# A graph network on one core: the stores of the running maxima issued by POOL between its gathers, 24 steps behind them

## The chip, the core and the metric

The kernel runs on one core of a Trainium2 chip. The core has TensorE (PE, matrix products), VectorE (DVE), ScalarE (ACT), GpSimd (POOL) and SyncE (SP), which run their own streams of instructions and wait for each other by semaphores, and 16 DMA engines that all of them share. SP and ACT issue transfers on hardware queues (q1, q10), POOL on a software queue (q0), for which it makes the descriptors itself. The metric is the time of the whole kernel on the device, in microseconds; less is better.

## What is computed

There are 6250 nodes with 256 features and 100000 edges, sorted by their destination `dst`. Three times, a value is gathered for each edge and the maximum is taken over the edges of each destination. Cut to what matters, with weights renamed:

```python
# round 0: one graph convolution, then a normalization
theta_x = (x[dst] - x[src]) @ theta_w.T + theta_b
e = relu(theta_x + x[src] @ phi_w.T + phi_b)
x = layernorm(x + where_finite(segment_max(e, dst), 0))
# rounds 1 and 2: messages with edge features he
hv = x @ W_in + b_in
for W, b in ((W_u0, b_u0), (W_u1, b_u1)):
    m = relu(concatenate([hv[src], he]) @ W + b)
    msg = segment_max(m, dst)
    hv = where(has_in, msg + hv, hv)
x = layernorm(x + relu(hv @ W_ro + b_ro))
```

## The kernel before

**Tiling.** Each of the 128 partitions owns 784 edges in a row (`STEPS`), so step `t` handles 128 edges, one a partition. A round first writes a table of one row of 256 floats a node to HBM, then goes through the 784 steps, and then turns the results into the next round's table. There are three rounds (`ROUNDS`).

**A step.** POOL gathers the 128 rows that the edges of step `t` name, 1 KB each, with one indirect transfer into one of the 48 slots of `gath` (`G`, line 520). In round 0 VectorE works on the slot itself; in rounds 1 and 2 TensorE adds the product with the edge features to it, two steps at a time (lines 705 and 708, four banks), and VectorE works on the sum. VectorE's instruction of line 338 writes the running maximum of the step into `hist`, a ring of 40 slots (`H`): it keeps the maximum of the step before it if the destination is the same, and starts anew if not. `state_done` counts these steps.

**The stores.** The running maxima of eight steps (`SC`) are one chunk; there are 98 chunks a round (`CHUNKS`). SP stores a chunk to the HBM tensor `runs` as soon as its eight states are there (`store_runs`, lines 432 to 437): 128 partitions with 8 KB each, 1 MB. `stored` counts these transfers for each of the five parts of the ring (`NS`), and VectorE waits for it before it writes over a part (line 330). SP issues in the order in which the code stands: all 98 stores of a round, then, in rounds 0 and 2, the loads of `x` for the normalization (line 453), which wait for the last state of round 0 or for the last sum of round 2.

**Behind the steps.** When all stores have landed, POOL reads one row a partition (line 529), VectorE joins maxima that go on from one partition to the next (line 352), POOL writes them back (line 532), and then it adds the row at each node's last edge to `hv_sb` with 49 indirect transfers (line 546), from which TensorE, ScalarE and VectorE make the next table.

**What sets the order.** Everything is written by hand; there is no scheduler. POOL's stream of a round is 784 gathers, each second one with a wait: in round 0, and in the first 48 steps of round 1, for the state 48 steps back, later for TensorE's sum of that pair, both so that a slot is free.

Of the kernel before, what the change touches and what calls it, by code (L numbers as in the profile page):

```python
# [15 lines left out]
SC = 8  # L16
CHUNKS = STEPS // SC
NS = H // SC
HC = 8
HE_CHUNKS = STEPS // HC  # L20
NHE = 4
BANKS = 4
TILES = -(-NODES // P)
GT = 7
# [13 lines left out]
def gnn_kernel(nc, a):  # L38
# [5 lines left out]
    runs_by_part = runs[0:SLOTS, :].rearrange("(p t) f -> p t f", p=P)  # L44
# [5 lines left out]
    with ctx:  # L50
        def sb(name, shape, dt=f32):
            return ctx.enter_context(nc.sbuf_tensor(name, shape, dt))
# [6 lines left out]
        hist = sb("hist", [P, H, D])  # L59
        he_sb = sb("he_sb", [P, NHE, HC // 2 * P])  # L60
        src_sb = sb("src_sb", [P, STEPS], i32)
# [67 lines left out]

        edge_ps = ctx.enter_context(nc.psum_tensor("edge_ps", [P, BANKS, 2 * D], f32))  # L130
        side_ps = ctx.enter_context(nc.psum_tensor("side_ps", [P, 4, 2 * D], f32))
# [18 lines left out]
        gathered = [sem(f"gathered{q}") for q in range(G // 2)]  # L150
        he_loaded = [sem(f"he_loaded{c}") for c in range(NHE)]
        pair_summed = sem("pair_summed")
        state_done = sem("state_done")
        stored = [sem(f"stored{c}") for c in range(NS)]
# [48 lines left out]
        def _(dve):  # L203
# [119 lines left out]
            def edge_maxima(r):  # L323
                fresh = lift if r == 0 else keep
                for t in range(STEPS):
# [9 lines left out]
                    if s > 0:  # L335
                        dve.wait_ge(state_done, s)
                    edges = gath[:, s % G, :] if r == 0 else edge_ps[:, (s // 2) % BANKS, (s % 2) * D:(s % 2 + 1) * D]
                    V.scalar_tensor_tensor(hist[:, s % H, :], hist[:, (s - 1) % H, :], fresh[:, t:t + 1], edges,  # L338
# [78 lines left out]
        @block.sync  # L417
        def _(sp):
            for to, of in conv_loads:
                sp.dma_start(to, of).then_inc(conv_loaded, 16)  # L420
            sp.wait_ge(cleared, CLEARS)
            for to, of in weight_loads:
                with nc.allow_non_contiguous_dma("small layouts"):
                    sp.dma_start(to, of).then_inc(w_loaded, 16)  # L424

            def write_table(r, g):
                for k, end in tile_pairs:
                    sp.wait_ge(product_out, (r * GROUPS + g) * GT + end)
                    sp.dma_start(tables[r][(g * GT + k) * P:(g * GT + end) * P, :].rearrange("(k p) f -> p k f", p=P),
                                 hist[:, GT + k:GT + end, :]).then_inc(staged_written, 16)  # L430

            def store_runs(r):
                for c in range(CHUNKS):
                    n = r * CHUNKS + c
                    sp.wait_ge(state_done, (n + 1) * SC)
                    at = n % NS * SC
                    sp.dma_start(runs_by_part[:, c * SC:(c + 1) * SC, :], hist[:, at:at + SC, :]).then_inc(stored[n % NS], 16)

            def load_x(n, g):

                if n == 0 and g == 0:
                    sp.wait_ge(state_done, STEPS)
                if n == 1 and g == 0:
                    sp.wait_ge(pair_summed, (ROUNDS - 1) * PAIRS)
                    sp.wait_ge(x1_kept, 16 * GROUPS)
                if g >= X_BUFS:
                    sp.wait_ge(norm_step, NORM_STEPS * (n * GROUPS + g - X_BUFS) + 2 * GT)
                to = gath[:, X_AT + g % X_BUFS * GT:X_AT + (g % X_BUFS + 1) * GT, :]
                if n == 0:
                    of = a["x"][g * GT * P:(g + 1) * GT * P, :].rearrange("(k p) f -> p k f", p=P)  # L450
                else:
                    of = x1[:, g * GT * D:(g + 1) * GT * D].rearrange("p (k f) -> p k f", f=D)
                sp.dma_start(to, of).then_inc(x_landed[g % X_BUFS], 16)

            def write_x1(g):
                sp.wait_ge(normed, (g + 1) * GT)
                sp.dma_start(x1[:, g * GT * D:(g + 1) * GT * D],
                             gath[:, GT:2 * GT, :].rearrange("p k f -> p (k f)")).then_inc(x1_kept, 16)

            def write_x1T(g):  # L460
                sp.wait_ge(turned_out, (g + 1) * GT)
                sp.dma_start(x1T[:, g * GT * D:(g + 1) * GT * D],
                             hist[:, 0:GT, :].rearrange("p k f -> p (k f)")).then_inc(x1T_written, 16)

            def write_out(g, k, end, rows):
                sp.wait_ge(normed, (GROUPS + g) * GT + end)
                sp.dma_start(a["out"][(g * GT + k) * P:(g * GT + end) * P, :].rearrange("(k p) f -> p k f", p=P)
                             if rows == P else a["out"][NODES - rows:NODES, :],
                             gath[:, GT + k:GT + end, :] if rows == P else normal[k][0:rows, :]).then_inc(staged_written, 16)

            for g in range(GROUPS):
                write_table(0, g)
            sp.wait_ge(setup_step, setup_at["none rows"])
            sp.dma_start(runs[NONE_LOW:NONE_ZERO + 1, :].rearrange("a f -> (a f)").unsqueeze(0),
                         none_rows.rearrange("p a f -> p (a f)")).then_inc(none_written, 16)
            store_runs(0)
            for g in range(X_BUFS):
                load_x(0, g)
            for g in range(GROUPS):
                write_x1(g)  # L480
                if g + X_BUFS < GROUPS:
                    load_x(0, g + X_BUFS)
                write_x1T(g)
                write_table(1, g)
            store_runs(1)
            for g in range(GROUPS):
                write_table(2, g)
            store_runs(2)
            for g in range(X_BUFS):
                load_x(1, g)  # L490
            for g in range(GROUPS):
                if g + X_BUFS < GROUPS:
                    load_x(1, g + X_BUFS)
                for k, end in tile_pairs:
                    last = g == GROUPS - 1 and end == GT
                    write_out(g, k, end, NODES - (TILES - 1) * P if last else P)
            sp.wait_ge(staged_written, WRITES * GROUPS * (ROUNDS + 1))

        @block.gpsimd
        def _(pool):  # L500
# [5 lines left out]
            for g in range(GROUPS):  # L506
                if g >= XT_BUFS:
                    pool.wait_ge(product, (g - XT_BUFS + 1) * GT)
                at = g % XT_BUFS * GT
                pool.dma_start(gath[:, at:at + GT, :].rearrange("p k f -> p (k f)"),  # L510
                               a["xT"][:, g * GT * D:(g + 1) * GT * D]).then_inc(xT_landed[g % XT_BUFS], 16)

            def gather_edges(r):
                for t in range(STEPS):
                    s = r * STEPS + t
                    if s % 2 == 0 and G <= s < STEPS + G:
                        pool.wait_ge(state_done, s - G + 2)
                    elif s % 2 == 0 and s >= G:
                        pool.wait_ge(pair_summed, (s - G) // 2 - PAIRS + 1)
                    pool.indirect_dma_start(gath[:, s % G, :], None, tables[r],  # L520
                                            bass.IndirectOffsetOnAxis(src_sb[:, t:t + 1], 0)
                                            ).then_inc(gathered[s % G // 2], 16)

            def join_partitions(r):
                for n in range((r + 1) * CHUNKS - NS, (r + 1) * CHUNKS):
                    pool.wait_ge(stored[n % NS], 16 * (n // NS + 1))
                if r == 0:
                    pool.wait_ge(setup_step, setup_at["rows to fix"])
                pool.indirect_dma_start(fix_rows[:, :], None, runs[0:SLOTS, :],
                                        bass.IndirectOffsetOnAxis(fix_from[:, 0:1], 0)).then_inc(fix_read, 16)  # L530
                pool.wait_ge(fix_joined, r + 1)
                pool.indirect_dma_start(runs, bass.IndirectOffsetOnAxis(fix_to[:, 0:1], 0), fix_rows[:, :],
                                        None).then_inc(fix_written, 16)
# [29 lines left out]
        def _(act):  # L563
# [8 lines left out]
            def load_he(r, c):  # L572
                n = (r - 1) * HE_CHUNKS + c
                if n >= NHE:
                    act.wait_ge(pair_summed, (n - NHE + 1) * HC // 2)
                act.dma_start(he_sb[:, n % NHE, :], a["he"][:, c * HC // 2 * P:(c + 1) * HC // 2 * P]
                              ).then_inc(he_loaded[n % NHE], 16)

# [78 lines left out]
        def _(pe):  # L657
# [35 lines left out]
            def messages(r):  # L693
                for p in range(PAIRS):
                    q = r * PAIRS + p
                    bank = edge_ps[:, q % BANKS, :]
                    if r > 0:
# [112 lines left out]
```

## Time and profile before

| | us |
|---|---|
| median of 3 runs | 3439.11 (3436.63 to 3442.66) |
| the profiled execution | 3440.92 |
| its span, first to last instruction | 3439.3 |
| busy: PE, DVE, ACT, POOL | 2027.4, 1453.2, 148.7, 2477.3 |
| 2352 gathers of line 520: busy, idle ahead of them | 2239.0, 793.8 |
| 294 stores: issue to landing, median | 5.1 |
| mean traffic of the DMA engines | 222 GB/s |

The profile shows one execution. An engine's busy time is the sum of its instructions; a POOL instruction that issues a transfer is busy while it makes the descriptors, and the transfer itself runs later on the DMA engines. "Issue" as the cause of idle time means that nothing in the profile held the engine. The parts of the profile used here are the list of queues, the chain of work that ended last, the groups of instructions by line, the waits, the order in time of an engine's instructions, and windows, which sum the busy time of each engine over a stretch.

### The profile page before, as it was taken

What the parts mean: (1) busy time and instruction counts of PE and PEld (TensorE: products, weight loads), DVE (VectorE), ACT (ScalarE), POOL (GpSimd) and SP (SyncE); (2) the same over time, 40 slices, a digit from 0 to 9 for tenths busy, and PEclk for the clock granted to TensorE, in tenths of its full rate; (3) what the DMA queues carried; (4) which work ended last, traced back from release to release, by engine and by line L of the source; (5) the groups of instructions that cost most, each with busy time, mean ns of one, the idle gap of its engine ahead of it and who ended that gap; (6) DMA issues with size and microseconds to landing.
All of it is one profiled execution on the core that took longest, in us unless ns stands there. A gap on an engine that the chain in (4) does not pass through costs nothing.

```text
span 3439.3 us, 19202 instructions
## 1 busy us (share of the span) xinstructions
PE 2027.4 (59%) x5026; PEld 952.8 (28%) x5026; DVE 1453.2 (42%) x3561; ACT 148.7 (4%) x352; POOL 2477.3 (72%) x2518
## 2 busy tenths in 40 slices
PE   5222212222221777787877778567777777777756
PEld 5111111111110533333333333253223222222224
DVE  2555555555554533333433333223333333333325
ACT  1000000000000200000000000030000000000012
POOL 0777777777776667777777777677777777777765
PEclk8555555555555899999999999899999999999979
DMA  5566666666666967776776777566676666767757
GB/s 196 194 219 207 219 210 218 209 217 211 220 208 195 295 223 248 241 242 236 246 248 236 247 241 242 170 138 225 229 242 229 240 238 231 242 228 242 237 155 168
DMA packets 260441, 763.80 MB, mean 222 GB/s; under 512 B 52675, under 2 KB 118317, under 8 KB 222702
## 3 DMA queue, kind: packets, MB, share of 16 engines
q0 software_dynamic: 135360, 334.92, 33.6%
q1 hardware_dynamic: 82638, 363.42, 27.8%
q10 hardware_dynamic: 42336, 64.24, 6.4%
q8 instruction: 41, 0.67, 0.1%
q14 instruction: 66, 0.54, 0.0%
HBM read 415.19 MB, written 347.19 MB: 222 GB/s over the span
## 4 chain that ended last, share of the span: by engine, by line
POOL 51%; DMA 20%; issue 17%; PE 7%; DVE 4%; SPq 1%; ACT 0%; POOLq 0%; DVEq 0%; ACTq 0%
POOL gath L520 46%; DMA gath<-table,src_sb 17%; POOL hv_sb L546 5%; PE edge_ps L708 4%; DVE hist L338 3%; PE edge_ps L662 2%; PE edge_ps L705 1%; DMA x1T<-hist 1%; SPq L424 1%; DMA runs<-hist 0%; DMA table<-hist 0%; DMA hv_sb<-runs,end_low 0%; DMA hv_sb<-runs,end_zero 0%; PE side_ps L733 0%; DMA runs<-fix_rows,fix_to 0%
## 5 line engine op out<-in xcount | busy, mean ns | idle before, releaser
L520 POOL DMA_INDIRECT gath<-table,src_sb x2352 | 2239.0, 952 | 793.8 <-issue 652.4
L338 DVE SCALAR_TENSOR_TENSOR hist<-hist,keep,edge_ps 128x256 f32<-128x256 f32 x1568 | 753.3, 480 | 1238.8 <-PE edge_ps L708 1192.8
L708 PE MATMUL edge_ps<-gath,ident 128*128 128x512 f32 x1568 | 868.4, 636 | 442.0 <-DMA gath<-table,src_sb 441.6
L705 PE MATMUL edge_ps<-w_e,he_sb 128*128 128x512 f32 x1568 | 828.3, 611 | 1.0 <-DVE hist L397 0.5
L671 PE MATMUL side_ps<-dst_f,onehot 128*128 128x512 f32 x200 | 147.8, 893 | 761.5 <-DVE onehot L258 761.5
L338 DVE SCALAR_TENSOR_TENSOR hist<-hist,lift,gath 128x256 f32<-128x256 f32 x784 | 379.7, 484 | 447.5 <-DMA gath<-table,src_sb 428.7
L708 PEld LDWEIGHTS edge_ps<-gath,ident 128*128 128x128 f32 x1568 | 278.3, 195 | 951.3 <-DMA gath<-table,src_sb 774.5
L705 PEld LDWEIGHTS edge_ps<-w_e,he_sb 128*128 128x128 f32 x1568 | 303.0, 196 | 375.2 <-issue 314.8
L671 PEld LDWEIGHTS side_ps<-dst_f,onehot 128*128 128x128 f32 x200 | 58.2, 321 | 839.7 <-DVE onehot L258 788.5
L546 POOL DMA_INDIRECT hv_sb<-runs,end_zero x98 | 151.7, 1548 | 32.7 <-issue 29.2
L588 ACT COPY hv_sb<-side_ps 128x256 f32<-128x256 f32 x98 | 36.5, 373 | 1929.2 <-PE side_ps L665 997.0
L733 PE MATMUL side_ps<-ident,gath 128*128 128x128 f32 x294 | 52.7, 313 | 102.8 <-DVE gath L378 36.6
L662 PE MATMUL side_ps<-w_theta,back_T 128*128 128x256 f32 x196 | 83.3, 572 | 11.9 <-issue 11.9
L606 ACT COPY gath<-hv_sb 128x256 f32<-128x256 f32 x98 | 39.6, 404 | 1158.0 <-DMA hv_sb<-runs,end_zero 1157.9
L546 POOL DMA_INDIRECT hv_sb<-runs,end_low x49 | 76.4, 1559 | 16.3 <-issue 14.6
L662 PEld LDWEIGHTS side_ps<-w_theta,back_T 128*128 128x128 f32 x196 | 62.3, 318 | 31.7 <-issue 12.3
L733 PEld LDWEIGHTS side_ps<-ident,gath 128*128 128x128 f32 x294 | 36.8, 157 | 119.0 <-issue 61.1
L662 PE MATMUL edge_ps<-w_n,hist 128*128 128x256 f32 x196 | 51.5, 409 | 24.7 <-ACT hist L615 24.7
L662 PE MATMUL edge_ps<-w_in_n,hist 128*128 128x256 f32 x196 | 57.2, 429 | 14.0 <-ACT hist L615 14.0
L662 PE MATMUL edge_ps<-gath 128*128 128x256 f32 x196 | 47.4, 408 | 23.6 <-ACT hist L569 13.1
L397 DVE TENSOR_TENSOR hist<-edge_ps,b_full 128x256 f32<-128x256 f32 x49 | 18.8, 420 | 85.0 <-PE edge_ps L662 81.9
L662 PE MATMUL edge_ps<-w_ro,hist 128*128 128x256 f32 x196 | 51.6, 394 | 1.9 <-DVE hist L408 1.9
(104 smaller groups left out, 773.4 us busy)
## 6 DMA issues: line engine op xcount, KB each, us to landing
runs<-hist SPq DMA_DIRECT2D x294, 1024.0 KB, 5.1
he_sb<-in_he ACTq DMA_DIRECT2D x196, 256.0 KB, 2.9
gath<-table,src_sb POOLq DMA_INDIRECT x2352, 3.1
table<-hist SPq DMA_DIRECT2D x63, 256.0 KB
gath<-in_xT POOLq DMA_DIRECT2D x7, 896.0 KB, 9.0
back_T<-in_xT ACTq DMA_DIRECT2D x49, 128.0 KB, 2.3
gath<-in_x SPq DMA_DIRECT2D x7, 896.0 KB, 9.8
x<-gath SPq DMA_DIRECT2D x7, 896.0 KB, 6.3
```

The lines of the kernel that those rows point to most:

```text
L338: V.scalar_tensor_tensor(hist[:, s % H, :], hist[:, (s - 1) % H, :], fresh[:, t:t + 1], edges, ALU.add if r == 0 else ALU.mult, ALU.max).t ...
L397: last = V.tensor_tensor(staged[t], product_ps[t], b_full[:, NEXT1, :], ALU.add)
L424: sp.dma_start(to, of).then_inc(w_loaded, 16)
L520: pool.indirect_dma_start(gath[:, s % G, :], None, tables[r], bass.IndirectOffsetOnAxis(src_sb[:, t:t + 1], 0)).then_inc(gathered[s % G // ...
L546: pool.indirect_dma_start(hv_sb[:, t, :], None, runs[0:SPARE, :], bass.IndirectOffsetOnAxis(rows, 0), compute_op=ALU.add).then_inc(row_lan ...
L588: nc.scalar.copy(hv_sb[:, i, :], back_ps).then_inc(back_kept, 1)
L606: nc.scalar.copy(work[k], hv_tile(g, k)).then_inc(tile_made, 1)
L662: last = T.matmul(to, left[:, h * P:(h + 1) * P], right[:, h, :], start=(h == 0), stop=(bias is None and h == KH - 1))
L671: last = T.matmul(query_ps[:, lo:hi], onehot[:, :], dst_f[:, lo:hi], start=True, stop=True)
L705: T.matmul(bank, he_sb[:, c % NHE, at:at + P], w_e[r - 1][:, :], start=True, stop=False)
L708: T.matmul(bank, ident[:, :], gath[:, at:at + 2, :].rearrange("p s f -> p (s f)"), start=False, stop=True).then_inc(pair_summed, 1)
L733: last = T.transpose(turned_ps[k][:, h * P:(h + 1) * P], tile[:, h * P:(h + 1) * P], ident[:, :])
```

## The change

SP no longer stores; `store_runs` is gone. POOL issues each store, with the same wait for the same states and the same addresses. It does so ahead of gather `t` where `t` is a multiple of 8 and at least 24 (`LATE`): chunk `(t - 24) / 8`. Chunks 95, 96 and 97 come behind the last gather of the round. Line numbers of the code ahead of POOL's part go down or up by a few; the gathers stay at line 520, the stores stand at line 509.

```diff
+LATE = 24
...
-            def store_runs(r):
-                for c in range(CHUNKS):
-                    n = r * CHUNKS + c
-                    sp.wait_ge(state_done, (n + 1) * SC)
-                    at = n % NS * SC
-                    sp.dma_start(runs_by_part[:, c * SC:(c + 1) * SC, :], hist[:, at:at + SC, :]).then_inc(stored[n % NS], 16)
...
-            store_runs(0)
...
-            store_runs(1)
...
-            store_runs(2)
...
+            def store_chunk(r, c):
+                n = r * CHUNKS + c
+                pool.wait_ge(state_done, (n + 1) * SC)
+                at = n % NS * SC
+                pool.dma_start(runs_by_part[:, c * SC:(c + 1) * SC, :], hist[:, at:at + SC, :]).then_inc(stored[n % NS], 16)
+
             def gather_edges(r):
                 for t in range(STEPS):
                     s = r * STEPS + t
+                    if t % SC == 0 and t >= LATE:
+                        store_chunk(r, (t - LATE) // SC)
                     if s % 2 == 0 and G <= s < STEPS + G:
                         pool.wait_ge(state_done, s - G + 2)
...
             def join_partitions(r):
+                for c in range(CHUNKS - LATE // SC, CHUNKS):
+                    store_chunk(r, c)
                 for n in range((r + 1) * CHUNKS - NS, (r + 1) * CHUNKS):
                     pool.wait_ge(stored[n % NS], 16 * (n // NS + 1))
```

POOL at the end of round 0, before: the last gathers into `gath`, then the read of `fix_rows`, which waits for the stores.

```order
745 L520 DMA gath<-table,src_sb 128x256 [waits state_done]
746 L520 DMA gath<-table,src_sb 128x256
747 L520 DMA gath<-table,src_sb 128x256 [waits state_done]
748 L520 DMA gath<-table,src_sb 128x256
749 L529 DMA fix_rows<-runs,fix_from 128x256 [waits stored1,stored2,stored0,setup_step,stored4,stored3]
```

The same place after; `runs<-hist` is a store of one chunk.

```order
838 L509 DMA runs<-hist 128x2048 [waits state_done]
839 L520 DMA gath<-table,src_sb 128x256 [waits state_done]
840 L520 DMA gath<-table,src_sb 128x256
841 L520 DMA gath<-table,src_sb 128x256 [waits state_done]
842 L520 DMA gath<-table,src_sb 128x256
843 L520 DMA gath<-table,src_sb 128x256 [waits state_done]
844 L520 DMA gath<-table,src_sb 128x256
845 L520 DMA gath<-table,src_sb 128x256 [waits state_done]
846 L520 DMA gath<-table,src_sb 128x256
847 L509 DMA runs<-hist 128x2048 [waits state_done] x3
848 L531 DMA fix_rows<-runs,fix_from 128x256 [waits stored1,stored2,stored0,setup_step,stored4,stored3]
```

One store now stands ahead of each eight gathers, and three stand between the last gather and the read.

SP at the end of round 0, before: the 98 stores of the round stand ahead of the loads of `x` into `gath`.

```order
34 L474 DMA runs<-gath 1x512 [waits setup_step]
35 L437 DMA runs<-hist 128x2048 [waits state_done] x98
36 L453 DMA gath<-in_x 128x7x256 [waits state_done]
37 L453 DMA gath<-in_x 128x7x256 x2
38 L457 DMA x<-gath 128x1792 [waits normed]
```

The same place after:

```order
34 L469 DMA runs<-gath 1x512 [waits setup_step]
35 L448 DMA gath<-in_x 128x7x256 [waits state_done]
36 L448 DMA gath<-in_x 128x7x256 x2
37 L452 DMA x<-gath 128x1792 [waits normed]
```

The loads wait for the last state themselves and have no store ahead of them on SP's queue any more.

## Rows read from the trace of the kernel before

**Rows 1.** The chain that ended last, from the page: shares by line.

```profile
POOL gath L520 46%; DMA gath<-table,src_sb 17%; POOL hv_sb L546 5%; PE edge_ps L708 4%; DVE hist L338 3%; PE edge_ps L662 2%; PE edge_ps L705 1%; DMA x1T<-hist 1%; SPq L424 1%; DMA runs<-hist 0%; DMA table<-hist 0%; DMA hv_sb<-runs,end_low 0%; DMA hv_sb<-runs,end_zero 0%; PE side_ps L733 0%; DMA runs<-fix_rows,fix_to 0%
```

**Rows 2.** Costliest group, from the page: count | busy, mean ns | idle before.

```profile
L520 POOL DMA_INDIRECT gath<-table,src_sb x2352 | 2239.0, 952 | 793.8 <-issue 652.4
```

**Rows 3.** Windows, three rounds: length, PE, PEld, DVE, ACT, POOL busy (count), PEclk, DMA, GB/s.

```profile
93.00:1080.00 987.00, 225.22 (x436) 124.88 (x436) 539.33 (x1455) 19.17 (x49) 749.07 (x780) 0.57 0.64 214
1200.00:2196.00 996.00, 794.46 (x1864) 340.17 (x1862) 375.81 (x785) 23.43 (x60) 742.95 (x784) 0.97 0.71 241
2320.00:3300.00 980.00, 742.42 (x1558) 288.38 (x1559) 373.79 (x778) 0.00 (x0) 741.11 (x783) 0.97 0.69 234
```

**Rows 4.** The waits: who for whom, us in total, times, longest.

```profile
POOL gath L520 <- DVE hist L338: 39.9, 131, 0.3
```

**Rows 5.** Line 437 (duration, first and last start); POOL in time: start, us.

```profile
L437 SPq DMA_DIRECT2D runs<-hist x294: 319/320/332, 100.5 to 3306.3; - x147
...
94.15 0.95 POOL L520 DMA_INDIRECT gath<-table,src_sb  x1 [0.30 <-issue]
95.40 0.95 POOL L520 DMA_INDIRECT gath<-table,src_sb  x1 [0.30 <-issue]
```

**Rows 6.** Line 510, POOL's plain loads: ns min/median/max; the first four in time.

```profile
L510 POOL DMA_DIRECT2D gath<-in_xT x7: 527/530/745, 1.4 to 47.2; - x7
...
1.41 2.37 POOL L510 DMA_DIRECT2D gath<-in_xT  x4 [0.24 <-issue]
```

**Rows 7.** All engines in order of time, end of round 0.

```profile
1078.56 0.94 POOL L520 DMA_INDIRECT gath<-table,src_sb  x1 [0.30 <-issue]
...
1081.32 1.00 DVE L338 SCALAR_TENSOR_TENSOR hist<-hist,lift,gath 128x256 f32<-128x256 f32 x2 [1.46 <-DMA gath<-table,src_sb]
...
1082.71 3.04 SPq L453 DMA_DIRECT2D gath<-in_x  x3
...
1088.52 0.95 POOL L529 DMA_INDIRECT fix_rows<-runs,fix_from  x1 [9.01 <-DMA runs<-hist]
1094.49 0.42 DVE L352 TENSOR_TENSOR fix_rows<-side_ps,fix_rows 128x256 f32<-128x256 f32 x1 [7.62 <-DMA fix_rows<-runs,fix_from]
1095.20 0.99 POOL L532 DMA_INDIRECT runs<-fix_rows,fix_to  x1 [5.74 <-DVE fix_rows L352]
```

**Rows 8.** Queues and an issue (page); landing times of lines 520, then 437.

```profile
q0 software_dynamic: 135360, 334.92, 33.6%
q1 hardware_dynamic: 82638, 363.42, 27.8%
...
fix_rows<-runs,fix_from POOLq DMA_INDIRECT x3, 5.7
...
DMA to landing us min/median/max: 2.6/3.1/6.7
...
DMA to landing us min/median/max: 4.2/5.1/6.0
```

**Rows 9.** POOL's last gather and VectorE's last two steps of round 1.

```profile
2194.52 0.94 POOL L520 DMA_INDIRECT gath<-table,src_sb  x1 [0.30 <-issue]
...
2202.53 1.00 DVE L338 SCALAR_TENSOR_TENSOR hist<-hist,keep,edge_ps 128x256 f32<-128x256 f32 x2 [0.72 <-PE edge_ps L708]
```

**Rows 10.** TensorE at the end of round 1, and one window of it.

```profile
2196.24 1.70 PE L708 MATMUL edge_ps<-gath,ident 128*128 128x512 f32 x2 [3.70 <-DMA gath<-table,src_sb]
2197.73 1.91 PE L705 MATMUL edge_ps<-w_e,he_sb 128*128 128x512 f32 x2
2199.44 1.34 PE L708 MATMUL edge_ps<-gath,ident 128*128 128x512 f32 x2
2200.61 1.02 PE L705 MATMUL edge_ps<-w_e,he_sb 128*128 128x512 f32 x2
2201.47 1.02 PE L708 MATMUL edge_ps<-gath,ident 128*128 128x512 f32 x2
...
2196.30:2199.00 2.70, 2.70 (x4) 1.23 (x5) 0.96 (x2) 0.00 (x0) 0.00 (x0) 0.57 0.60 233
```

## The prediction

> **What bounds the kernel now.** Read the chain of work that ended last first. Its largest part is POOL at the gathers of line 520, 46% of the span [rows 1]. Then read that line's group in the list of costly groups: 2352 gathers, 952 ns each, and the idle time ahead of them is put down to "issue", which means that POOL waited for nothing that the profile shows [rows 2]. Then read the windows over the three gather streams, one a round: 780, 784 and 783 gathers in stretches of 987, 996 and 980 us, some 1.25 to 1.27 us a gather in each, although the DMA share goes from 0.64 to 0.71 and TensorE's clock from 0.57 to 0.97 [rows 3]. A pace that no other load changes is POOL's own: 0.95 us of making descriptors and a gap of 0.30 us, 1.252 us a gather, and 784 gathers fill a round almost without a break. Everything behind POOL waits for gathers. When POOL waits for a state, that wait is never longer than the 0.3 us gap that it has anyway [rows 4].
>
> So POOL is the engine that may take no further work in these streams, and the change gives it 294 more instructions.
>
> **What the change takes away.** SP issued the 294 stores at about 320 ns each [rows 5]. SP had nothing else to do there, so taking them away frees no time on the path. Could the gathers get faster without SP's stores beside them? SP's first store is at 100.5 us; ahead of it two gathers start 1.25 us apart, at 94.15 and 95.40 [rows 5], which is the pitch of the streams. Gain: zero.
>
> **What it adds to POOL.** Of the 98 stores of a round, 95 lie between gathers (chunk 0 ahead of gather 24, chunk 94 ahead of gather 776), and 3 come behind the last gather. 3 x 95 = 285 stores lie in a stream that has no slack, so each costs the path its whole time on POOL.
>
> That time has no row of its own. The nearest row is the plain transfer of the same kind that POOL issues at the start, 128 partitions with 7 KB each (a store has 128 with 8 KB): 527 / 530 / 745 ns, and four of them back to back take 2.37 us with no idle time between them, so 0.59 us a piece with the slow first one and 0.54 us without it [rows 6]. Open is whether a gap of 0.30 us comes on top, as ahead of a gather. What speaks for "no": the gap is absent between the plain ones, and it is present ahead of an indirect transfer that was not queued behind anything: VectorE ends at 1094.49 + 0.42 = 1094.91 us and the scatter of line 532 starts at 1095.20 [rows 7]. It looks like a fixed prelude of an indirect transfer, and each gather pays it already. I take 0.54 us.
>
> - Forecast: 285 x 0.54 = **154 us**.
> - Lower bound by rows: if the store could run in the 0.30 us gap of the gather behind it, 0.54 - 0.30 = 0.24 us, 285 x 0.24 = 68 us. Lower still, nothing, if POOL's time did not set the pitch.
> - Upper bounds: 0.53 + 0.30 = 0.83 us gives 237 us; the slowest row and a gap, 0.745 + 0.30 = 1.045 us, gives 298 us.
>
> **The wait that comes with it.** A store waits for state 8(c+1) when POOL stands ahead of gather 8c+24, so VectorE may lie 16 steps behind, 16 x 1.25 = 20 us. A gather lands in 2.6 to 6.7 us [rows 8], and at the end of round 0 the last gather starts at 1078.56 and VectorE's last step ends at 1082.32 [rows 7]. In round 1 the last gather starts at 2194.52 and VectorE's last step ends at 2203.53, a distance of 9 us [rows 9]. All under 20 us: the wait is met beforehand. Cost zero; if the cover were gone, all gathers behind the store would stand, and with them TensorE. In the other direction VectorE needs chunk c stored 40 steps on, 16 steps behind the new place of the store, again 20 us, and a store lands in 4.2 to 6.0 us [rows 8]: zero.
>
> **One queue for both.** Stores now stand in the queue of the gathers. By the queues' rows (share x 3439.3 us over their MB) q0 spends 3.45 us of each engine on a MB, q1 2.63 us: 0.45 us for a gather of 0.131 MB, 2.76 us for a store of 1.05 MB [rows 8]. Eight gathers and a store need 8 x 0.45 + 2.76 = 6.4 us of each DMA engine; POOL will need 8 x 1.252 + 0.54 = 10.56 us to issue them. The queue is not the limit; gathers behind a store land up to 2.8 us later, which 48 buffers cover.
>
> **The ends of rounds.** Two of the three last stores go out while POOL would wait for VectorE (2.8 us from the end of the last gather, 1079.50, to 1082.32 [rows 7]), and cost nothing. The last one now has them ahead of it in its queue, and SP, no longer held by it, issues three loads of x (896 KB each, 2.75 MB, at 2.63 us a MB 7.2 us of DMA) beside it in rounds 0 and 2. In round 0 the queue holds until about 1080.0 + 2 x 2.76 = 1085.5 us, the last store another 2.76, and half of the time from 1082.7 goes to the loads: it ends near 1094.5, plus 1.4 us (4.2 less 2.76) to land, where line 529 started at 1088.52 before: +7 us. The read of line 529, which took 5.7 us to land [rows 8], beside the loads, would then take about 3: -3. In round 1 there are no loads, and the distance of 9 us lets the two earlier stores finish: 0; round 2 about +1. Sum **+5 us**, bounds 0 and +12.
>
> **A rule beside it.** The trace puts the making of a plain transfer at 0.53 us of an engine that never rests [rows 6]. The Trainium skill, "DMA: Bandwidth & Descriptors", section "Issuing engines are not separate DMA queues", says that all issuing engines end on the same 16 DMA engines and that the time of initiating a transfer "is usually small relative to the DMA itself". Read as advice, it makes it indifferent who issues, and the sum would be the ends of rounds alone, some 3444 us; the rows for POOL say that small is not free here.
>
> **Sum.** The profiled execution took 3440.9 us (span 3439.3); 3440.9 + 154 + 5 = 3599.9 us; the median of the runs shown is 1.8 us below it, so 3598 us.
>
> **Rivals.**
> - *The gap comes on top* (0.83 us a store): for it, every instruction of POOL in the streams has it, and no row shows a plain transfer between indirect ones. 3439 + 237 + 5 = 3681 us, with the slow price 3742 us. Chance 0.25.
> - *The store hides in the gather's prelude*: 3439 + 68 + 5 = 3512 us. For it, 652 us of gaps lie in the streams [rows 2]; against it, a gather has never used the gap behind another. Chance 0.07.
> - *Not slower*: the pitch is not POOL's making of descriptors but the pace at which the gathers' queue takes them, and a transfer made in between is free. It decides if POOL has at least 0.54 us of unseen slack in eight gathers. 3439 to 3444 us. Against it: landings vary between 2.6 and 6.7 us while the pitch stays. This is also what the page's rule would give. Chance 0.05.
> - *The queue becomes the bound*: a store holds the gathers behind it for its whole landing, 5.1 us, and the fastest pace of gathers that the trace shows is TensorE's catching up, a pair in 2 x 0.86 = 1.72 us [rows 10]. 8 x 0.86 + 5.1 = 12.0 us instead of 10.56: 285 x 1.4 = 400 us more, 4000 us. It decides once eight gathers and a store take over 10.56 us in the queue. Chance 0.05.
> - *TensorE's clock*: after 3.70 us of idle time the granted clock was 0.57 for some 3 us, near the lower of its two levels (1.2 of 2.4 GHz), and two matmuls took 1.91 instead of 1.02 us [rows 10]. One such spell costs 1.7 us of a slack of 10.56 - 4 x 1.72 = 3.7 us, and nothing. Only if the low level lasted through rounds 1 and 2, a pair would take 2 x 1.71 = 3.42 us against 2.64 us of POOL: 784 x 0.78 = 610 us, 4210 us. Chance 0.03.
>
> **How the numbers follow.** The forecast has 0.55, with its own range 3580 to 3625 us (0.50 to 0.60 us a store, 0 to 12 us of ends). The range reaches over the likeliest rival, 3565 to 3710 us, and leaves out the others, 0.20. A difference of 0.2%, 7 us, is about what a measurement of this kernel can tell from no change. Slower 0.95; same 0.04; faster 0.01.
>
> **What would show it.** In the changed kernel's page a group of 294 plain transfers on POOL of some 0.53 us; the streams each some 51 us longer; the idle time ahead of the gathers still "issue", about 0.30 us for each; 4 pairs on TensorE in 10.56 us; no wait of POOL for VectorE at the store's line but at the ends of rounds. The prediction is wrong if idle time appears ahead of the stores, if the gathers' 0.95 us move, or if POOL waits for states.

## The result, and the profile after

The changed kernel takes 3619.58 us (median of 8 runs, 3616.03 to 3620.91) against 3439.29 us (8 runs) for the kernel before: a ratio of 1.0523, with a 95% interval of 1.0512 to 1.0535, so 180 us more. The forecast was 3598 us with a range of 3565 to 3710 us. The profiled execution took 3623.44 us, its span is 3621.6 us, 182.3 us more than before.

The chain that ended last, and the costliest group of the page, which answer to [rows 1, 2], and the group of the stores on POOL:

```profile
POOL gath L520 49%; DMA gath<-table,src_sb 11%; POOL hv_sb L548 4%; POOL runs L509 4%; PE edge_ps L710 3%; DVE hist L340 2%; PE edge_ps L664 2%; PE edge_ps L707 2%; DMA x1T<-hist 1%; DMA runs<-hist 1%; SPq L426 1%; DMA table<-hist 0%; DMA hv_sb<-runs,end_low 0%; DVE gath L380 0%; DMA hv_sb<-runs,end_zero 0%
...
L520 POOL DMA_INDIRECT gath<-table,src_sb x2352 | 2249.5, 956 | 791.5 <-issue 665.3
...
L509 POOL DMA_DIRECT2D runs<-hist x294 | 172.8, 588 | 9.2 <-DVE hist L340 8.8
```

POOL is still the bound, and the stores stand in the chain as a part of it. Their bars, 172.8 us, are almost the whole difference. The gathers have the idle time that they had before (791.5 against 793.8 us), so the pace of the gathers has not changed; their bars grew by 10.5 us in all. The idle time ahead of the stores is 9.2 us for 294 of them.

What the trace before could not show is a store between two gathers. POOL in order of time, in round 0 (start, length, idle time ahead):

```profile
591.17 0.95 POOL L520 DMA_INDIRECT gath<-table,src_sb  x1 [0.30 <-issue]
592.11 0.60 POOL L509 DMA_DIRECT2D runs<-hist  x1
593.01 0.97 POOL L520 DMA_INDIRECT gath<-table,src_sb  x1 [0.30 <-issue]
594.29 0.95 POOL L520 DMA_INDIRECT gath<-table,src_sb  x1 [0.30 <-issue]
```

The store starts where the gather ends, with no gap, and the gather behind it has its usual gap of 0.30 us. The gap belongs to the gather, as the prediction read it from the scatter of line 532. The stores take 0.588 us on average, and the gather right behind one takes 0.97 us in place of 0.95.

The wait for VectorE is shown by the list of waits (who for whom, us in total, times, longest). Three stores waited, one in each round, the last one:

```profile
POOL runs L509 <- DVE hist L340: 8.8, 3, 3.7
```

The end of round 0, which answers to [rows 7], and the same place in round 2:

```profile
1140.71 0.95 POOL L520 DMA_INDIRECT gath<-table,src_sb  x1 [0.30 <-issue]
...
1141.66 1.16 POOL L509 DMA_DIRECT2D runs<-hist  x2
1143.43 1.00 DVE L340 SCALAR_TENSOR_TENSOR hist<-hist,lift,gath 128x256 f32<-128x256 f32 x2 [1.43 <-DMA gath<-table,src_sb]
...
1144.46 8.08 SPq L448 DMA_DIRECT2D gath<-in_x  x3
1144.73 0.54 POOL L509 DMA_DIRECT2D runs<-hist  x1 [1.92 <-DVE hist L340]
...
1156.01 0.99 POOL L531 DMA_INDIRECT fix_rows<-runs,fix_from  x1 [10.74 <-DMA runs<-hist]
...
1164.83 1.62 POOL L548 DMA_INDIRECT hv_sb<-runs,end_low  x1 [1.72 <-DMA runs<-fix_rows,fix_to]
...
3482.79 3.09 SPq L448 DMA_DIRECT2D gath<-x  x3
...
3484.09 0.53 POOL L509 DMA_DIRECT2D runs<-hist  x1 [3.16 <-DVE hist L340]
...
3496.79 0.99 POOL L531 DMA_INDIRECT fix_rows<-runs,fix_from  x1 [12.16 <-DMA runs<-hist]
```

Two stores go out in the shadow of VectorE's last steps, as foreseen. In both rounds the loads of `x` are issued ahead of the last store, and the read of the fix rows starts 11 to 13 us after that store's issue.

Both traces can be cut at POOL's landmarks: the first gather of a round, the end of its last gather, the read of the fix rows (line 529, now 531), the first add (line 546, now 548). The table gives the lengths in us, each worked out from the start times of those rows in order of time.

| kernel | stream 0, 1, 2 | last gather to fix read, rounds 0, 1, 2 | fix read to first add |
|---|---|---|---|
| before | 991.8, 981.7, 981.6 | 9.0, 13.1, 12.5 | 9.4, 6.3, 9.2 |
| changed | 1053.7, 1039.4, 1039.7 | 14.3, 11.4, 17.0 | 8.8, 6.3, 6.4 |

The streams grew by 61.9, 57.7 and 58.1 us, together 177.7 us of the 182.3. The two other columns grew by 4.8 us: +4.8 in round 0, -1.7 in round 1, +1.7 in round 2. Everything else is the same within 1.5 us.

### The profile page after: what moved, and what is told of

It reads as the page before. It is cut to its first block, busy times and chain, and to the rows that moved or that the text cites. A ratio compares the mean times of both kernels' runs of the same rounds, so it can differ in the third digit from the quotient of the medians.

```text
span 3621.6 us, 19202 instructions
## 1 busy us (share of the span) xinstructions
PE 2123.8 (59%) x5026; PEld 971.6 (27%) x5026; DVE 1463.4 (40%) x3561; ACT 148.2 (4%) x352; POOL 2661.7 (73%) x2812
## 4 chain that ended last, share of the span: by engine, by line
POOL 57%; issue 18%; DMA 14%; PE 7%; DVE 4%; SPq 1%; ACT 0%; POOLq 0%; DVEq 0%; ACTq 0%
POOL gath L520 49%; DMA gath<-table,src_sb 11%; POOL hv_sb L548 4%; POOL runs L509 4%; PE edge_ps L710 3%; DVE hist L340 2%; PE edge_ps L664 2%; PE edge_ps L707 2%; DMA x1T<-hist 1%; DMA runs<-hist 1%; SPq L426 1%; DMA table<-hist 0%; DMA hv_sb<-runs,end_low 0%; DVE gath L380 0%; DMA hv_sb<-runs,end_zero 0%
## 5 line engine op out<-in xcount | busy, mean ns | idle before, releaser
L520 POOL DMA_INDIRECT gath<-table,src_sb x2352 | 2249.5, 956 | 791.5 <-issue 665.3
L710 PE MATMUL edge_ps<-gath,ident 128*128 128x512 f32 x1568 | 915.5, 668 | 461.3 <-DMA gath<-table,src_sb 458.1
L707 PE MATMUL edge_ps<-w_e,he_sb 128*128 128x512 f32 x1568 | 858.0, 631 | 1.0 <-DVE hist L399 0.5
L707 PEld LDWEIGHTS edge_ps<-w_e,he_sb 128*128 128x128 f32 x1568 | 315.3, 204 | 399.2 <-issue 339.5
L509 POOL DMA_DIRECT2D runs<-hist x294 | 172.8, 588 | 9.2 <-DVE hist L340 8.8
```

Source lines behind the costliest of these rows:

```text
L509: pool.dma_start(runs_by_part[:, c * SC:(c + 1) * SC, :], hist[:, at:at + SC, :]).then_inc(stored[n % NS], 16)
L707: T.matmul(bank, he_sb[:, c % NHE, at:at + P], w_e[r - 1][:, :], start=True, stop=False)
L710: T.matmul(bank, ident[:, :], gath[:, at:at + 2, :].rearrange("p s f -> p (s f)"), start=False, stop=True).then_inc(pair_summed, 1)
```

## The experiments

Two theories were to be told apart. **A**: what costs the time is the time that POOL needs to issue a plain transfer, in a stream where it never rests. **B**: what costs it is that 1 MB of data now stands in the queue of the gathers (or that the stores come late, or that SP's order is gone).

### The place on POOL without the data

SP stores as before; POOL issues a small transfer in the places of the stores, with the same waits.

```diff
+                    if t % SC == 0 and t >= LATE:
+                        probe_chunk(r, (t - LATE) // SC)
...
+            def probe_chunk(r, c):
+                n = r * CHUNKS + c
+                pool.wait_ge(state_done, (n + 1) * SC)
+                pool.dma_start(probe[n], part_no[:, :]).then_inc(probed, 16)
```

> SP stores the chunks as in the kernel before. At each of the 294 places where the changed kernel has a store on POOL, POOL issues a plain transfer of 128 partitions with 4 bytes each (512 bytes in all) of a constant tile to scratch memory, with the same wait. Theory A, the time that POOL needs to make the descriptors of a plain transfer is what the change costs: the transfer has as many rows as a store, so its group stands at 0.53 to 0.59 us, each gather stream grows by 50 to 58 us, and the time is 3600 to 3615 us. Theory B, the stores' data in the gathers' queue costs the time: no data is left there, 3439 to 3443 us. A mix would lie between, and its distance from 3620 us is the share of the data.

Measured: 3685.43 us, ratio 1.0727 (1.071 to 1.0743): slower than the changed kernel, which neither theory had. The streams are 1059.0, 1037.8 and 1050.1 us, against 1053.7, 1039.4 and 1039.7 in the changed kernel. The rest is at the ends: last gather to fix read 20.5, 28.6 and 24.0 us, and 13.7 and 13.5 us to the first add in rounds 0 and 2. The group of the transfers, the queues (packets, MB, share of 16 engines) and the landing of SP's stores, from this run's page:

```profile
q0 software_dynamic: 144768, 335.09, 46.5%
q1 hardware_dynamic: 82638, 363.42, 37.9%
...
L519 POOL DMA_DIRECT2D probe<-part_no x294 | 173.3, 590 | 49.2 <-DVE hist L341 48.8
...
runs<-hist SPq DMA_DIRECT2D x294, 1024.0 KB, 13.9
```

and the wait ahead of the transfers, from its list of waits:

```profile
POOL probe L519 <- DVE hist L341: 48.8, 13, 13.4
```

A transfer of 512 bytes takes POOL 590 ns, as the store of 1 MB does (588). That is A's half. But beside 294 such transfers, 0.15 MB, the packets of q0 went from 33.6% of 3439 us to 46.5% of 3680 us, from 1156 to 1711 us, and those of q1 from 27.8% to 37.9%, from 956 to 1395 us. Together that is 3.4 us of every DMA engine for each tiny transfer. By the trace's records of packets it is the packets of the other transfers that took longer: those of the gathers (4 KB each) 323 ns on average in place of 208, those of the stores (8 KB) 518 in place of 336, while the tiny transfers' own took 16 ns each. Stores then land in 13.9 us in place of 5.1, and VectorE falls so far behind that 13 of the waits are real ones. The Trainium skill, "DMA: Bandwidth & Descriptors", section "Specifications", gives 512 B as the smallest piece for the full rate and says that below it the engine does a read-modify-write. Whether that is the mechanism these runs don't show. The next one has pieces of that size, and with it a second difference: the 128 pieces of 4 bytes are written into one stretch of 512 bytes, and here each piece has such a stretch for itself.

```diff
-                pool.dma_start(probe[n], part_no[:, :]).then_inc(probed, 16)
+                pool.dma_start(probe[n], ident[:, :]).then_inc(probed, 16)
```

> As the run with 4 bytes a partition (SP stores the chunks, POOL issues a plain transfer to scratch memory in the places of the changed kernel's stores), but with 512 bytes a partition, 64 KB in all. Open after that run was why it took 3685 us where its streams were as long as the changed kernel's: its ends of rounds were 47 us longer than before, SP's stores landed in 13.9 us in place of 5.1, and the queues' share was up. If that came from the 4-byte pieces, each of which holds the DMA engines far longer than its bytes, then here the streams are again 58 to 62 us longer each and the ends as before: 3439 + 178 = 3617 us, with SP's stores back at about 5 us. If it came from mixing POOL's plain writes with SP's stores, the ends stay long, 3660 us or more.

Measured: 3611.32 us, ratio 1.0502 (1.0486 to 1.0518). Streams 1050.3, 1037.8, 1037.8; ends 9.0, 13.7, 13.1 and 9.4, 6.3, 9.6 us, as before. The same lines of the page as above, with the landing of the transfers themselves:

```profile
q0 software_dynamic: 144768, 354.21, 34.0%
q1 hardware_dynamic: 82638, 363.42, 25.6%
...
L519 POOL DMA_DIRECT2D probe<-ident x294 | 173.2, 589 | 16.5 <-DVE hist L341 16.0
...
runs<-hist SPq DMA_DIRECT2D x294, 1024.0 KB, 5.1
probe<-ident POOLq DMA_DIRECT2D x294, 64.0 KB, 2.1
```

With 64 KB in place of 512 bytes the queues' shares and the stores' landing are back, and the kernel is 74 us faster than with the tiny transfers. 294 transfers with a sixteenth of the stores' bytes, and SP still storing, cost 172.6 us of the 180. The streams are 3125.9 us in sum, against 3132.8 in the changed kernel. These 7 us are no cost of the data either: the median gather takes 946 ns in this run and 949 in the changed kernel, 3 ns x 2352 = 7 us, and the run below that has the stores themselves in POOL's streams, and a median of 946 ns too, comes to 3126.3 us. Theory B has no room left in the streams.

### The two parts apart: ends and streams

SP stores chunks 0 to 94 and POOL the last three of a round:

```diff
-                    if t % SC == 0 and t >= LATE:
-                        store_chunk(r, (t - LATE) // SC)
...
+            store_runs(0, 0, CHUNKS - LATE // SC)
...
```

The last three stores of a round have semaphores of their own here and in the next run.

> One part alone: SP stores chunks 0 to 94 of each round as before, POOL only the last three, behind its last gather. Theory A: the streams are as before, and only the ends of rounds are left. By the two traces these are worth, from the last gather's end to the first read of line 546 or 548, +4.8 us in round 0, -1.7 us in round 1 and +1.7 us in round 2, so some +5 us: 3444 us, with the read of the fix rows landing some 3 us sooner in round 2 and the last store some 6 us later in rounds 0 and 2. Rival: the ends cancel, and the change's excess over 285 times the store's bar lies in the streams alone: 3439 us, within 0.1%.

Measured: 3442.31 us, ratio 1.0012 (1.0003 to 1.0021), which is +4 us. The ends are those of the changed kernel: 14.4, 11.4 and 16.3 us to the fix read, 8.6, 6.3 and 6.3 us on. The streams are those of the kernel before (991.7, 979.9, 979.7).

The other way round, POOL stores chunks 0 to 94 and SP the last three, ahead of its loads:

```diff
-                for c in range(CHUNKS - LATE // SC, CHUNKS):
-                    store_chunk(r, c)
...
+            store_runs(0, CHUNKS - LATE // SC, CHUNKS)
...
```

> The other part alone: POOL stores chunks 0 to 94 in the streams, SP the last three of each round, ahead of its loads of x. Theory A: 285 times 0.59 us and some 7 us of longer gathers, 3439 + 175 = 3614 us, 5 us under the changed kernel. If the ends cancel, 3619 us. If the data in the queue costs anything at the streams, it is in here too, so the streams are as long as in the changed kernel under both theories.

Measured: 3614.47 us, ratio 1.0512 (1.0498 to 1.0527), +176 us. The streams are 1050.8, 1037.7 and 1037.8 us. The two parts, 4 and 176 us, add up to the whole change, 180 us, within their intervals of some 3 and 5 us to either side.

### Twice the instructions, the same bytes

```diff
-                pool.dma_start(runs_by_part[:, c * SC:(c + 1) * SC, :], hist[:, at:at + SC, :]).then_inc(stored[n % NS], 16)
+                for k in range(0, SC, SC // 2):
+                    pool.dma_start(runs_by_part[:, c * SC + k:c * SC + k + SC // 2, :],
+                                   hist[:, at + k:at + k + SC // 2, :]).then_inc(stored[n % NS], 16)
```

> The changed kernel with each store in two transfers of half the size (128 partitions with 4 KB each), one right behind the other: the same bytes, twice the instructions. Theory A (POOL's time for each instruction): 285 more bars of 0.53 to 0.59 us on the path, 3620 + 151 to 168 = 3771 to 3788 us. Theory B (data in the queue): the bytes are the same, 3620 to 3630 us. A third reading, that the time grows with the bytes or descriptors' length and not with their number, gives a bar of about half for each half: 3620 us as well, but with bars of 0.30 us.

Measured: 3800.65 us, ratio 1.1052 (1.1035 to 1.1069), 181 us above the changed kernel. The group, from the page:

```profile
L510 POOL DMA_DIRECT2D runs<-hist x588 | 339.5, 585 | 5.5 <-DVE hist L340 5.2
```

and POOL in order of time at one place:

```profile
606.49 0.95 POOL L522 DMA_INDIRECT gath<-table,src_sb  x1 [0.30 <-issue]
607.44 1.15 POOL L510 DMA_DIRECT2D runs<-hist  x2
608.90 1.00 POOL L522 DMA_INDIRECT gath<-table,src_sb  x1 [0.30 <-issue]
610.20 0.99 POOL L522 DMA_INDIRECT gath<-table,src_sb  x1 [0.30 <-issue]
611.49 0.94 POOL L522 DMA_INDIRECT gath<-table,src_sb  x1 [0.30 <-issue]
```

Theory A, and 13 us over the top of what it gave. A half is no cheaper than the whole (585 ns), and the gathers right behind carry a second, smaller price: 1.00 and 0.99 us in place of 0.95 behind two plain transfers, 0.97 behind one. How much that is in sum has to be read between runs with the same median gather. Where it is 946 ns, the gathers' bars are 2235.7 us with no plain transfer in the streams (POOL with the last three alone), 2243.6 with one for each eight gathers (POOL with all but the last three) and 2261.6 us here: 8 us for the first 285 and 18 us for the second. Where it is 949 ns, in the kernels before and after, the first cost 10.5 us. The second 285 made the streams 3305.9 - 3126.3 = 179.6 us longer, 0.63 us each.

### Fewer instructions, the same bytes

Fourteen steps to a chunk:

```diff
-G, H = 48, 40
-SC = 8
+G, H = 48, 42
+SC = 14
-LATE = 24
+LATE = 28
```

> The changed kernel with 14 steps to a chunk in place of 8 (SC = 14, H = 42, LATE = 28): 56 stores a round of 128 partitions with 14 KB each, 54 of them between gathers: the same bytes in 168 instructions. Theory A: 162 bars of 0.59 us and the longer gathers, 3439 + 96 + 5 to 10 = 3540 to 3550 us, if a bar doesn't grow with the bytes of a row. If it grows with the bytes (a row of 14 KB costs 14/8 of a bar), the time stays near 3620 us. Theory B (data in the queue): 3620 us, as the bytes are the same, or more at the ends, where the last store has 1.8 MB.

Measured: 3553.85 us, ratio 1.0325 (1.0309 to 1.0341), 66 us under the changed kernel:

```profile
L509 POOL DMA_DIRECT2D runs<-hist x168 | 99.0, 589 | 10.5 <-DVE hist L340 10.3
...
runs<-hist POOLq DMA_DIRECT2D x168, 1792.0 KB, 7.1
```

A row of 14 KB costs POOL what a row of 8 KB, 4 KB, 512 bytes or 4 bytes does: 589, 588, 585, 589, 590 ns. The time follows the number of instructions alone. The streams grew by 104.3 us for 162 stores, 0.64 us each. It is 4 us over the expectation's upper end. The kernel before, measured beside it, had 3444 us and not 3439, which is the larger part of that; the ends are another (15.7, 12.2 and 18.0 us to the fix read).

### The wait

`LATE = 8` puts a chunk's store right behind its last gather, `LATE = 16` eight steps behind:

```diff
-LATE = 24
+LATE = 8
```

> The changed kernel with LATE = 8 in place of 24: the store of a chunk stands right behind the last gather of that chunk, so POOL must wait until VectorE has worked on a gather that has just been issued. It tests the claim that the wait in the change costs nothing because VectorE is at most 16 steps behind. From the start of the last gather to the end of VectorE's last step the traces show 3.8 us in round 0 and 5.0 to 9.0 us in rounds 1 and 2; less the gather's own 0.95 us that is an idle time of 2.8 us and 4 to 8 us ahead of each store. If so: 98 x 2.8 + 196 x 4.3 = 1120 us more, some 4700 us, at most 5500 us. If the distance of VectorE were no matter, 3620 us.

Measured: 4852.6 us in one run. The list of waits has

```profile
POOL runs L509 <- DVE hist L340: 1249.0, 294, 6.2
```

so every store waits, 4.2 us on average, and that is the whole of the 1233 us above the changed kernel. The 1120 us were 10% short: 3.1 us in round 0 and 4.8 us on average later, where 2.8 and 4.3 were taken. The run shows one more thing, the store's own time where POOL was idle ahead of it each time (ns min/median/max, first and last start):

```profile
L509 POOL DMA_DIRECT2D runs<-hist x294: 581/581/591, 101.7 to 4715.3; - x147
```

An idle time ahead does not make a store behind a gather cheap: 0.581 us here, 0.588 us without one.

```diff
-LATE = 24
+LATE = 16
```

> The changed kernel with LATE = 16: VectorE may be 8 steps, 10 us, behind the gathers. Its distance is 4 to 9 us in the traces, and longer for moments where a transfer lands late. Expected: no idle time ahead of the stores but for a few, 3620 to 3630 us. If the distance is often over 10 us, each such store costs the excess, and 24 was needed.

Measured: 3622.29 us, ratio 1.052 (1.0504 to 1.0536), the same as with 24 steps. Ten microseconds cover VectorE's distance; only the last store of each round waited, 10.3 us in all.

### Another engine, and the loads at the ends

ScalarE issues the stores, behind its own work of a turn of 16 steps:

```diff
-                    if t % SC == 0 and t >= LATE:
-                        store_chunk(r, (t - LATE) // SC)
...
+                    for c in range(max(0, 2 * i - 2), 2 * i):
+                        store_chunk(r, c)
```

> The stores issued by ScalarE, which has 4% of its time busy and a hardware queue of its own, 22 steps behind their chunk at most and 6 at least, in place of POOL. It takes POOL out and leaves the rest of the change (stores late, SP's loads of x no longer held by them). Theory A: POOL's streams are as in the kernel before, 3439 to 3445 us. If it is the lateness of the stores or the loss of SP's order that costs the time, 3600 us or more.

Measured: 3450.23 us, ratio 1.0026 (1.0015 to 1.0038), +9 us; streams 993.1, 982.4 and 982.4 us. In its trace half of the stores start over 22 us behind their state in rounds 1 and 2, as late as in the changed kernel or later (17 us); in round 0 they are not late, 0.03 us at the median. So late stores and SP without them cost the streams 3 us at most. The time is 5 us over the expected, and the kernel before, measured beside it, had 3444 us and not 3439. The profiled run has longer ends (9.9, 15.5 and 16.5 us to the fix read, 7 us more than before, and 3 us less from there to the first add in round 2); no run takes apart why.

The ends had one more claim, that the loads of `x` hold up the read of the fix rows. The kernel before, with the first loads waiting for that read:

```diff
                 if n == 0 and g == 0:
                     sp.wait_ge(state_done, STEPS)
+                    sp.wait_ge(fix_read, 16)
                 if n == 1 and g == 0:
                     sp.wait_ge(pair_summed, (ROUNDS - 1) * PAIRS)
                     sp.wait_ge(x1_kept, 16 * GROUPS)
+                    sp.wait_ge(fix_read, 16 * ROUNDS)
```

> The kernel before, with SP's first loads of x in rounds 0 and 2 also waiting until the fix rows have been read. It tests the other side of the term for the ends of rounds: in the traces the read of the fix rows takes 9.4 us up to the first add in round 0 and 9.2 us in round 2 where the loads run beside it, and 6.3 us where they don't. If the loads are the cause, both become 6.3 us and the kernel is 6 us faster, 3433 us, ratio 0.998, unless the loads, now later, are late for VectorE (they land some 10 us after their issue, the first added rows 8 us after their own). If not, 3439 us.

Measured: 3438.30 us, ratio 1.0003 (0.9994 to 1.0012): no change. POOL at the end of round 0 of this run:

```profile
1086.87 0.94 POOL L531 DMA_INDIRECT fix_rows<-runs,fix_from  x1 [7.52 <-DMA runs<-hist]
1089.75 1.60 SPq L455 DMA_DIRECT2D gath<-in_x  x3
...
1090.46 0.99 POOL L534 DMA_INDIRECT runs<-fix_rows,fix_to  x1 [2.65 <-DVE fix_rows L352]
1097.42 1.61 POOL L548 DMA_INDIRECT hv_sb<-runs,end_low  x1 [5.96 <-DMA runs<-fix_rows,fix_to]
```

The read is now waited for 2.65 us in place of 5.74 [rows 7], so the loads were what held it. But the write behind it is waited for 5.96 us, where the changed kernel's round 0 has 1.72 us: the loads now hold that one. The cause was right and the gain wrong, as the collision only moved by one transfer: in the trace the ends of rounds 0 and 2 are 2.2 us shorter together, where 6 us were expected.

No version here is faster than the kernel before.

## Why the prediction was right, and where it was off

- **What bounds the kernel**: right. POOL's pitch of 1.25 us for a gather stayed under every change of data, queue and lateness, but for the 0.02 to 0.05 us of the gathers right behind a plain transfer.
- **Zero for the stores taken from SP**: right. With SP's queue free of them no stream got shorter, neither here nor in the run with ScalarE (993.1, 982.4 and 982.4 us).
- **285 stores on the path**: right. Two of the last three lie in the shadow of VectorE's last steps, and the sum of the streams over 285 gives 177.7 / 285 = 0.62 us a store.
- **0.54 us a store, 154 us**: this is the term that was mis-sized; it measured 177.7 us. A store behind a gather has a bar of 0.588 us, and 0.581 us even where POOL was idle for 4.2 us ahead of it. The 0.53 us is that of plain transfers behind plain ones. The seven loads of the row took 745, 592, 532 and 530 ns back to back and 530, 527 and 527 ns after idle times, by the trace's records, and the last store of each round took 0.53 to 0.54 us. Not all plain ones behind plain ones are so short (the second of two halves takes 0.58 us, and the last store of a round 0.57 us in the run with 16 steps), and no run shows what makes the difference. But none of the seven stood behind a gather, where the stores were to stand. With the measured bar the term is 285 x 0.588 = 167.6 us. The other 10 us are the longer gathers, 10.5 us over the whole kernel, of which the prediction had nothing; that the gathers' 0.95 us might move stands only among its signs of being wrong, and they did, to 0.956 us on average.
- **No gap ahead of a store**: right, and the rival with the gap, 3681 us, is out: 592.11 is the end of the gather at 591.17.
- **No wait**: right, at 24 steps, and still at 16. Where the cover is gone, at 8 steps, it costs 1233 us.
- **One queue**: right. Stores landed in 4.4 us (5.1 before) and gathers in 2.9 us (3.1 before), and the rival of a full queue, 4000 us, is out. So is the one of TensorE's clock: its granted clock was 0.56, 0.94 and 0.93 in the three streams (0.57, 0.97 and 0.97 before), near the lower of its two levels in round 0 and near the upper one later, as before, and in the streams POOL never waited for TensorE beyond its 0.3 us gap.
- **The ends, +5 us**: 4.8 us in the traces, 4 us in the run with the ends alone. By rounds it was +4, 0 and +1, and came out +4.8, -1.7 and +1.7, so the sum is closer than its parts. In round 0 its halves were +7 and -3, and came out +5.3 and -0.6: the loads still held the read there.
- **The rule beside it**, that of the Trainium skill, "DMA: Bandwidth & Descriptors", section "Issuing engines are not separate DMA queues", that initiating a transfer is usually small relative to it: in the changed kernel the store's bar is 0.59 us, and it lands in 4.4 us, so the trace agrees with the words. Read as advice it fails here by 176 us, as the initiating engine never rests; the sum that it would give, 3444 us, is what the run with ScalarE comes near to (3450 us). The Trainium skill, "Perfetto Trace Analysis", section "DMA Optimizations", has the advice that fits POOL here: where the making of descriptors is the bottleneck, balancing the transfers across the engines that can issue them may help. The kernel before does that, and the run with ScalarE does it in another way.

## What to carry to other kernels

Ask of an engine that issues transfers whether it ever rests in the stretch in question; if it does not, each instruction that it is given costs its whole bar, however little it moves. Count instructions there, not bytes: 14 steps to a store cost 66 us less than 8 steps, and two halves 181 us more. And price an added instruction from rows in which it stands behind the kind of instruction that it will stand behind; plain transfers behind plain ones were too cheap a price for one behind a gather, here by a tenth.

## What was not expected of the hardware

- The time that POOL needs for a plain transfer of 128 rows doesn't depend on their length: 590 ns at 4 bytes, 589 at 512 bytes, 585 at 4 KB, 588 at 8 KB, 589 at 14 KB. It depends more on what stands ahead: 581 ns or more behind a gather, idle time or not, and down to 527 ns behind another plain one.
- A plain transfer lengthens the indirect ones behind it: 0.97 us on average for the first behind one, 1.00 and 0.99 us behind two, against 0.95 us.
- Beside 128 pieces of 4 bytes to HBM the packets of other transfers took 3.4 us more of each DMA engine each time, and the landing of the stores nearly tripled (13.9 against 5.1 us); 128 pieces of 512 bytes landed in 2.1 us and left the stores' 5.1 us as they were. A probe with the least data is not the gentlest probe.
